# Products of a block of ones in front of TensorE's waits, in a twelve-sublayer decoder

**Profile.** How to read it: one execution, slowest core, us unless ns; L and a number is a source line. 1 busy time by engine, 2 the same in 40 slices (tenths; PEclk the granted TensorE clock), 3 DMA queues, 4 the chain that set the end, 5 groups by cost and what they waited for, 6 DMA issues and landing times. The chain is left out here.

```text
span 5091.7 us, 63762 instructions
## 1 busy us (share of the span) xinstructions
PE 4342.9 (85%) x23432; PEld 2333.7 (46%) x23432; DVE 2631.3 (52%) x5937; ACT 1908.5 (37%) x3552; POOL 990.6 (19%) x1124
## 2 busy tenths in 40 slices
PE   6798889889679888988967988898896898889888
PEld 3454444643344444464344544446434454444643
DVE  6656343744655634364465563436446555343644
ACT  3243222536324322253632432226363243222636
POOL 2121110323212111032321211003232121100322
PEclk8898899989789899998978989999797898999989
DMA  2000100000100010000010001000001000100000
GB/s 81 1 3 28 59 6 0 3 18 1 57 1 3 28 59 6 0 3 18 2 56 1 3 28 59 6 0 3 18 3 55 1 3 28 59 6 3 1 18 5
DMA packets 20912, 93.11 MB, mean 18 GB/s; under 512 B 5228, under 2 KB 14444, under 8 KB 17796
## 3 DMA queue, kind: packets, MB, share of 16 engines
q1 hardware_dynamic: 20580, 88.80, 4.6%
HBM read 86.70 MB, written 2.10 MB: 17 GB/s over the span
## 5 line engine op out<-in xcount | busy, mean ns | idle before, releaser
L217 POOL TENSOR_SCALAR rstd_e<-mean_var 128x4 f32<-128x4 f32 x120 | 27.5, 229 | 2421.5 <-DVE mean_var L183 2421.0
L2199 DVE TENSOR_TENSOR arena<-ps,arena 128x512 f32<-128x512 f32 x256 | 176.5, 691 | 466.3 <-ACT arena L2149 466.3
L2149 ACT ACTIVATE arena<-ps 128x512 f32<-128x512 f32 x288 | 172.0, 597 | 605.6 <-PE ps L2097 605.5
L1644 ACT ACTIVATE arena<-ps 77x512 f32<-77x512 f32 x384 | 196.4, 591 | 417.7 <-PE ps L1562 417.7
L2096 PE MATMUL ps<-xT,w_even 128*128 128x512 f32 x576 | 307.7, 616 | 3.1 <-DVE arena L2186 3.1
L2551 PE MATMUL ps<-w_even,w_odd 128*128 128x512 f32 x640 | 303.4, 618 | 2.8 <-issue 2.8
L2103 PE MATMUL ps<-arena,w_even 128*128 128x512 f32 x576 | 294.9, 594 | 7.0 <-DVE arena L2199 4.8
L766 PE MATMUL ps<-xT,w_even 128*128 128x512 f32 (+1 forms) x544 | 269.5, 619 | 0.4
L2097 PE MATMUL ps<-arena,w_even 128*128 128x512 f32 x512 | 265.0, 599 | 0.0
L206 DVE TENSOR_TENSOR y_tok<-ps,x_tok 128x512 f32<-128x512 f32 x72 | 49.4, 686 | 344.5 <-PE ps L704 265.2
L1835 PE MATMUL ps<-arena,w_odd 128*128 128x512 f32 x512 | 220.4, 592 | 0.0
(11 more groups left out here) (441 smaller groups left out, 9353.7 us busy)
## 6 DMA issues: line engine op xcount, KB each, us to landing
w_even<-in_w SPq DMA_DIRECT2D x4, 6916.0 KB, 19.1
w_even<-in_w SPq DMA_DIRECT2D x4, 3313.5 KB, 10.8
w_odd<-in_w SPq DMA_DIRECT2D x4, 2824.5 KB, 9.7
w_odd<-in_w SPq DMA_DIRECT2D x4, 2095.0 KB, 8.5
w_odd<-in_w SPq DMA_DIRECT2D x4, 2048.0 KB, 15.1
x_in<-in_x SPq DMA_DIRECT2D x10, 256.0 KB, 2.9
w_odd<-in_w SPq DMA_DIRECT2D x4, 577.0 KB, 3.3
result<-x_tok SPq DMA_DIRECT2D x8, 256.0 KB, 2.3
```

Source lines behind the costliest of these rows:

```text
L1644: nc.scalar.activation(m["PT"][j % 2][:, c, :], bank(2 + c)[0:KC, :], ACT.Exp, scale=scale)\
L2149: nc.scalar.activation(e_sg[i % 2], bank(i % 2), ACT.Silu).then_inc(e_silu.sem, 1)
L2199: j = nc.vector.tensor_tensor(e_h[i % 2], bank(2 + i % 2), e_sg[i % 2], ALU.mult)
```

**Old kernel.**

| what | value |
|---|---|
| median time of 3 runs | 5091.27 us (5081.23 to 5100.21) |
| span of the profiled execution | 5091.7 us |
| TensorE busy with products | 4342.9 us, 85% of the span |
| VectorE busy | 2631.3 us, 52% |
| ScalarE busy | 1908.5 us, 37% |
| GpSimd busy | 990.6 us, 19% |
| mean granted TensorE clock | 0.902 of full speed |

**Reference program.**

```python
x = _layernorm(x + L0_attn(x))                 # linear attention, elu features
x = _layernorm(x + L0_xattn(ctx_1024, x))      # two attentions with softmaxed features, small FFN
x = _layernorm(x + L0_ffn(x))                  # 32 experts, top 8, and a shared one
x = _layernorm(x + L1_attn(x))                 # 16 heads of 64
x = _layernorm(x + L1_xattn(x, ctx_1024))      # 16 heads of 8, 77 context tokens
x = _layernorm(x + L1_ffn(x))                  # 128 -> 512 -> 512 -> 512 -> 128
x = _layernorm(x + L2_attn(x))                 # linear attention
x = _layernorm(x + L2_xattn(x, ctx_1024, ctx_1024, mask))
x = _layernorm(x + L2_ffn(x))                  # 8 experts, top 2, and 8 shared ones
x = _layernorm(x + L3_attn(x))                 # with relative positions
x = _layernorm(x + L3_xattn(x, ctx_1024, ctx_1024, mask))
x = _layernorm(x + L3_ffn(x))                  # 2 iterations over 8 experts, then a refinement
```

**Modification.** A new helper issues n products of a block of ones (128 x 128, bf16) with itself, read four times over as 512 columns, into a PSUM bank that holds nothing at that point; nothing reads the result. The helper is called in front of waits of TensorE with the counts below. Three of the calls have a wait in front of them that was not there before.

```diff
+        def pe_hold(k, n):
+            for _ in range(n):
+                nc.tensor.matmul(bank(k), ones_bf[:, :], ones_bf[:, :].rearrange("p (r k) -> p r k", r=1)
+                                 .to_broadcast([P, 4, P]), start=True, stop=True)
...
         def pe_l0a(pe):
             def project(j):
+                if j in (1, 2):
+                    pe_hold(0, 5)
...
             def project_heads(g):
+                if g:
+                    pe.wait_ge(a_mul.sem, a_mul[6])
+                    pe_hold(2, 22)
                 pe.wait_ge(a_on.sem, a_on[NB * g + NB - 1])
...
             def kv(n, j):
+                if (n, j) in ((0, 0), (0, 7), (1, 3), (1, 7)):
+                    if (n, j) == (0, 0):
+                        pe.wait_ge(x_M_ready.sem, 1)
+                    pe_hold(4, 10 if (n, j) == (0, 0) else 4)
...
             def heads(n, j):
+                if (n, j) in ((0, 0), (0, 5), (1, 1), (1, 5)):
+                    pe_hold(4, 2 if (n, j) == (0, 0) else 7)
...
+            pe_hold(0, 18)
             pe_turn_state(pe, "x2", 1)
             hidden(1)
+            pe_hold(0, 9)
             pe_l0f_route(pe, 0)
...
             def down(g, p):
                 i = FP.index((g, p))
                 rows = P if p < 16 else 64
+                if i == 8:
+                    pe.wait_ge(f_bias.sem, f_bias[1])
+                if i in (1, 8):
+                    pe_hold(5, 7)
...
                     if b == 0 and p == 0:
                         pe.wait_ge(c_qc.sem, c_qc[L, g])
+                    if (j, p) in ((0, 1), (1, 0)):
+                        pe_hold(2, 3)
...
                 def turn_max(j):
+                    if j == 0:
+                        pe_hold(2, 4)
...
                     if j + 1 < 8:
                         pe.wait_ge(k_mx.sem, k_mx[L, j + 1])
+                    else:
+                        pe_hold(0, 4)
...
                 if L == L1X:
+                    pe_hold(1, 9)
                     pe_turn_state(pe, L1X, 0)
...
                 if L == L2X:
+                    pe_hold(1, 8)
                     pe_l2f_route(pe, 0)
+                if L == L3X:
+                    pe_hold(1, 4)
                 pe_project_heads(pe, L, 1)
...
                     if c == 0:
                         pe_turn_state(pe, L1X, g)
+                    if i == 2:
+                        pe_hold(4, 10)
                     pe_l1f_gate_up(pe, i)
...
         def pe_l2a(pe):
             for g in G:
+                pe_hold(5, 4 if g else 12)
                 pe_turn_state(pe, L1F, g)
...
+            pe_hold(7, 10)
             for g in G:
                 pe.wait_ge(d_feat.sem, d_feat[g])
...
+            pe_hold(2, 10)
             turn_weights(0)
+            pe_hold(2, 2)
             spread(0, 0)
...
         def pe_l3a(pe):
             for g in G:
+                if g:
+                    pe_hold(0, 4)
                 pe_turn_state(pe, L2F, g)
...
                 if i == 17:
+                    pe_hold(2, 15)
                     pe_context_queries(pe, L3X, 0)
...
             def spread(g):
+                if g == 0:
+                    pe_hold(2, 5)
                 pe.wait_ge(i_sel.sem, i_sel[g])
...
                 for n in range(10):
+                    if g == 0:
+                        pe_hold(2, 1)
...
+                if g:
+                    pe_hold(0, 3)
                 pe.wait_ge(i_taken.sem, i_taken["refine", g, 1])
...
+                if g:
+                    pe_hold(0, 3)
                 pe.wait_ge(i_taken.sem, i_taken["refine", g, 2])
...
             refine(1)
             nc.tensor.drain().then_inc(layer_done.sem, 1)
+            pe_hold(0, 36)
```

**Predicted.** The prediction took one TensorE instruction stream, slowed by low clock, to bound the kernel. From 5091 us it subtracted 210 us of gain and added 60 us of overrun, giving 4941; it forecast 4945 us, between 4850 and 5065.

**Effect.** Run time went down by 1.2%.

The changed kernel took 5027.95 us (5020.24 to 5030.16) against 5090.16 us; the ratio is 0.988 (95% interval 0.9868 to 0.9893), so 62 us faster, where 146 us were forecast.

A forecast was written before the change was run, and what follows sets the result against it.

The forecast's parts named there:

- What bounds the kernel: Whole kernel: one TensorE instruction stream, busy for 85% of the span, at a mean granted clock of 0.902.
- The price: At the added products: 280 us in all, mostly fitting in TensorE's waits, with 60 us running over.
- 60 us of overrun: Added products begun at low clock, or in shorter waits inside loops, outlast their waits by 60 us in all.
- 0.22 us a product: Each added product at full clock takes about 0.22 us: 70 us per step for about 320 products.
- The gain: Products behind filled gaps run at higher clock: 210 us come back from a ceiling of 350 us.
- The 350: Ceiling in us: what low clock costs if TensorE is busy for 70% of its 998 us, half of that time.
- The share of 60%: Part of the ceiling coming back, 210 us: not every gap is filled, and some waiting moves to VectorE.
- the fall was put down to gaps: The clock falls after TensorE's gaps; 32 small products behind a 1.45 us gap took 1.94 us, against 1.08 at full clock.

**Why the prediction was right in direction and wrong in size.**

The time before was 5090 us, the change made it 5028, and 4945 (at most 5065) was forecast. So the direction and the range held, but the gain is 62 us and not 146.

- **What bounds the kernel: right.** TensorE's stream sets the time, and its clock costs much. The products at the waits gain 78 us by raising the clock: without them, but with the three added waits, the kernel took 5106 us at a granted clock of 0.901; with them 5028 us at 0.952; and with the same products of 8 rows in place of 128, 5203 us at 0.885. The Trainium skill, "TensorE: Matmul & The Clock Gate", Part 1: The HAM clock gate, says that a gate sets the clock by how busy TensorE has been, and that it falls back when TensorE is idle. Filling waits raised the clock from 0.901 to 0.952, which agrees; the 0.885 with products of 8 rows shows that being busy is not enough in this case.
- **The price: right as a sum, in part by luck.** 60 us of overrun were forecast, without a working. Laid over each other, the two traces have 65 us of longer gaps. 0.22 us a product was assumed from four in 1.06 us, which is 0.265 each; 224 products where nothing waited made their stretch 0.216 us longer each and the launch 0.26 us. Where the price fell was not foreseen: 23 us of it at one place, the spread of the last sublayer, where ten single products stood between narrow products that waited for nothing, cost up to 0.65 us each, and the clock fell all the same. Without the 15 products per step there the kernel took 5003 us, 24 us less, at the same clock.
- **The gain: the step that failed.** The low clock was priced at 350 us, as half of the time that TensorE was taken to be busy in it, and 60% of that, 210 us, was to come back. The stretches between the gaps got 132 us shorter. The 350 was not the fault: TensorE was busy for 760 of the 998 us of low clock, which makes 380 us by the same sum. The share of 60% was. The low time fell from 998 to 485 us, by 51%, and in the stretches between the gaps TensorE's own products got 157 us cheaper, 41% of 380. Of these 157 us, 25 only became waits of TensorE: in three stretches the clock rose from about 0.6 to 0.8 or 0.9 and the time fell only from 25 us to about 22, with VectorE busy for as long as before.
- **Why so much stayed low: the fall was put down to gaps, and the change filled the gaps ahead of a loop and not those within it.** The largest piece left was the loop of the first context sublayer. The changed kernel had 27 us of low clock per step there, of 121 us per step in all, where the kernel before had 18; the loop took 60.5 us per step for 56.3 before, a loss of 17 us over the launch. The clock fell there behind a wait of 0.9 to 1.4 us that each round has at full clock. Once it was low, the wait was 0.2 us, there was no gap left to see, and it stayed low over 20 to 27 us of products that mostly have 32 or 77 rows. The products at the start of the loop did not matter (5006 us without them, 5003 with, both without the ones in the spread). Four products of 128 rows in every round of it did: 51.0 us per step, 0.9 us low, and with fuller gaps elsewhere 4957 us for the launch, 33 us less than without them. The same four with 8 rows, which keep TensorE as busy, gave none of it (5002 us): the clock then fell behind 20 us in which TensorE was busy for 19.5. So 9.5 us per step, 38 us per launch, of the missing gain lay in this one loop. That what matters is the rows that products fill is shown for these two widths, not how many are needed. (The figures per step are each from one profiled execution.) The rest of what stayed low was not taken apart; 17 us or more per step of it lie behind the spread of the last sublayer in every kernel but the one with twice the products (3 us).
- **What the forecast did not ask: whether the calls depend on each other.** Against the kernel with the waits only, the products between the sublayers alone gained 18 us and those inside the loops alone 60, both together 103 (all without the spread). The 25 us between are barely above the uncertainty. With the products between the sublayers alone, the loop of the first context sublayer, which had none, was at low clock for 41 us per step and took 6 us more than with no products anywhere.

The main cause of the outcome: 325 us of added products cost 65 us, since most stand in waits, and cut the low-clock time from 998 to 485 us, which is worth 132 us, 78 us less than the 210 forecast. The best kernel run took 4957 us, 2.6% below the kernel before: no products where nothing waits, gaps filled to their end, and wide products in every round of the narrow loop.

**What to carry to other kernels.**

Look for low granted clock in windows, and then ask of each low stretch what stood in front of it and what keeps it low. Where a gap stood in front, fill it with wide products. In a loop of products of few rows look at a round at full clock too, since at low clock its wait is hidden, and put wide products into every round. Put filler products where a wait is left over in the trace, as many as the wait holds, and not singly between narrow products that wait for nothing. When the clock comes back, price the gain by the whole round and not by TensorE's products: where another engine's chain is as long, the freed time can turn into a wait.

**What the runs showed of the hardware.**

- The granted clock fell from 1.00 to 0.50 at 1704.1 us behind 20 us in which TensorE was busy for 19.5 us, with products of 8, 32 and 77 rows (a kernel with four filler products of 8 rows in each round of the first context loop). With four of 128 rows in the same place the clock of that loop stayed at 1.00 but for its first microsecond.
- It fell as well while single products of 128 rows took turns with products of 8 rows, in three of four steps, behind a wait of 0.80 us. With two wide ones for each narrow one it did not. Window of the changed kernel:

```profile
2362.00:2371.00 9.00, 9.00 (x16) 2.29 (x15) 2.08 (x4) 2.34 (x4) 8.91 (x8) 0.53 0.00 0
```

- A loop can stay at low clock by itself: at full clock its round took 5.6 us with wide products in it, at low clock 8.8 us without a wait worth filling.
- A single wide product between narrow ones cost 0.42 us at full clock and 0.65 us at low clock, each of two together 0.32 us, and in streaks of eight 0.216 us.
- Unchanged code moved by up to 8 us in a step with what ran ahead of it, and single executions of the kernel before took from 5081 to 5109 us, so 10 us in 5000 between single executions are no verdict on an edit.
